# A recurrent chain beside an attention layer: chunks walked back and forth, five blocks more held in place

## The chip, the cores and the metric

The kernel runs on all 8 cores of one Trainium2 chip, one program for all of them. The time is the device time in microseconds of the slowest core. The profile shows one execution on its slowest core, core 5.

## The reference

```python
xn = layernorm(x)                                        # x: 4 x 1024 x 1024, fp32
s  = causal_attention(xn)                                # 32 query heads, 8 key heads of 32, with rope, then @ wo.T
x_norm  = layer_norm(xn, in_gamma, in_beta)
thought = x_norm[:, -1, :] @ agg_w + agg_b               # ONE row of 1024 for each batch
for _ in range(4):
    t = gelu(layer_norm(thought, pn_gamma, pn_beta) @ d1_w + d1_b)     # 1024 -> 4096, exact gelu
    thought = thought + (t @ d2_w + d2_b)                              # 4096 -> 1024
broadcast = thought @ bc_w + bc_b
out = layer_norm(xn + sigmoid(xn @ gate_w + gate_b) * broadcast, out_gamma, out_beta)
return x + s * silu(out)
```

## The kernel before

Two cores share a batch; each owns 512 of its 1024 rows. The program of each engine is written out by hand along one list of **slots**: `("x", t)` transposes a tile of x; `("k", block, e, part)` and `("q", pair, e, part)` are half products of the key and query projections (12 matmuls each); `("v", j)` and `("g", c, i)` are products for values and gate (24 matmuls); `("s", g, u)` is one of 20 score units of key head g, so 160 in all, which are followed by three `("tail", i)`; `("o", c, i)` and `("o7",)` make the output projection; `("end", i)` holds what is left. The main weights are read in chunks of 1 MB into one buffer, `raw` (later two, `raw_o`): ScalarE copies their high part (L706), VectorE their low part (L842). W_K is the first chunk and the first of the query chunks, W_Q0, the next.

Beside this runs the **chain**, the computation on one row that ends in `broadcast`. Its matrices are 136 uses of blocks of 1 MB. One use is a **burst**: four matmuls with one column as weights, in four column groups of the array (L1129; the trace shows eight matmul records for each), into the bank `cp`. Four bursts of d1 make one of four chunks of 1024 columns; ScalarE copies `cp` to `fsb` (L716), a **sel** of four small matmuls turns the row into columns (L1140), VectorE adds the bias. After the fourth chunk one gelu runs over all 32 columns (L721), then the 16 bursts of d2 add up in `cp`, and one sum and one sel follow. Between the steps stand a mean, a variance and a normalisation.

A planner, `place_chain`, puts each burst, sel or statistic into a half of a slot: it adds up costs (`SLOT_US`, `BURST_US`, `LOAD_US` and the rest) and moves on when the next piece is not due yet. Each engine executes what its slot holds, in order, so a piece that waits holds up all behind it on its engine.

SyncE issues nearly all loads, in slot order. The blocks go through a **ring** of four places of 1 MB, `ring`; a place is loaded again when its burst is done (`ring_used`). Three blocks, the last of d2, stay in `kept` for the whole run. So 124 + 3 blocks are read.

The end: from `AGAIN_AT`, the slot after the broadcast is there, x is read again; VectorE and GpSimd work through four tiles (`Z_AT`, L1008 to L1015), then the product with s and the sum with x (L888, L889), and SyncE stores.

## Time and profile before

| | us |
|---|---|
| median of 2 runs | 680.91 (679.3 to 682.52) |
| the profiled execution | 680.62 |
| its span on core 5, the slowest | 678.8 |
| spans of the 8 cores | 665.9 to 678.8 |

The profiled execution is 0.3 us below the median, and its time is 1.8 us more than its span. TensorE is busy for 87% of the span, the 16 DMA engines for 84%, VectorE 45%, GpSimd 32%, ScalarE 28%. The granted TensorE clock is 0.91 of full speed on this core.

### The profile page before, as it was taken

What the parts mean: (1) busy time and instruction counts of PE and PEld (TensorE: products, weight loads), DVE (VectorE), ACT (ScalarE), POOL (GpSimd) and SP (SyncE); (2) the same over time, 40 slices, a digit from 0 to 9 for tenths busy, and PEclk for the clock granted to TensorE, in tenths of its full rate; (3) what the DMA queues carried; (4) which work ended last, traced back from release to release, by engine and by line L of the source; (5) the groups of instructions that cost most, each with busy time, mean ns of one, the idle gap of its engine ahead of it and who ended that gap; (6) DMA issues with size and microseconds to landing.
All of it is one profiled execution on the core that took longest, in us unless ns stands there. A gap on an engine that the chain in (4) does not pass through costs nothing.

```text
span 678.8 us, 9180 instructions; the slowest of 8 cores (665.9 to 678.8 us)
## 1 busy us (share of the span) xinstructions
PE 589.5 (87%) x3597; PEld 308.0 (45%) x3597; DVE 303.0 (45%) x606; ACT 190.2 (28%) x303; POOL 219.0 (32%) x143
## 2 busy tenths in 40 slices
PE   3698999999999999977898979899998987499960
PEld 3554434343377677742342434233433332157960
DVE  5751303213120244313666554565656601355997
ACT  4540202111021111002342433444233454253310
POOL 3401101001010000010735638284717393543354
PEclk9798899989989999996997978799598979699985
DMA  8999999969979999999875998799299969997103
GB/s 252 318 323 341 305 333 271 283 195 250 277 212 291 274 322 342 300 247 302 259 211 153 309 301 270 221 320 314 122 271 360 335 245 304 303 331 246 63 1 124
DMA packets 30747, 178.22 MB, mean 263 GB/s; under 512 B 4080, under 2 KB 4976, under 8 KB 11760
## 3 DMA queue, kind: packets, MB, share of 16 engines
q1 hardware_dynamic: 30448, 177.56, 84.0%
q8 instruction: 29, 0.48, 0.3%
q14 instruction: 14, 0.11, 0.1%
q10 hardware_dynamic: 256, 0.07, 0.0%
HBM read 169.16 MB, written 8.39 MB: 262 GB/s over the span
## 4 chain that ended last, share of the span: by engine, by line
PE 64%; DMA 14%; DVE 11%; issue 6%; POOL 3%; ACT 2%; DVEq 0%; ACTq 0%; POOLq 0%
PE pb L1033 26%; PE cp L1129 18%; DMA ring<-in_chain_w 9%; PE pa L1047 6%; PE pb L1091 5%; PE pb L1058 4%; DMA raw<-in_main_w 3%; PE tp L1140 2%; DMA kept<-in_x 2%; DVE junk L872 1%; DVE mxa L879 1%; PE pb L1072 1%; POOL rstd L604 1%; DMA qs<-mt 1%; PE pb L1094 1%
## 5 line engine op out<-in xcount | busy, mean ns | idle before, releaser
L766 ACT ACTIVATE pr<-pb 128x512 f32<-128x512 f32 (+1 forms) x160 | 86.0, 555 | 164.2 <-PE pb L1091 94.1
L1033 PE MATMUL pb<-xt,hl 128*128 128x512 f32 x288 | 120.1, 573 | 0.6 <-DVE xt L836 0.6
L593 POOL TENSOR_TENSOR acc<-acc,pr 128x1536 f32<-128x1536 f32 (+5 forms) x48 | 102.5, 2135 | 17.4 <-ACT pr L766 14.3
L872 DVE CUSTOM_DVE_ANT_0 junk<-pa,mask_q 128x256 bf16<-128x256 f32 (+1 forms) x128 | 67.1, 555 | 85.9 <-PE pa L1047 79.9
L1129 PE MATMUL cp<-ring,t_in 128*1 128x512 f32 x576 | 82.0, 643 | 9.5 <-DMA ring<-in_chain_w 5.2
L1033 PEld LDWEIGHTS pb<-xt,hl 128*128 128x128 f32 x288 | 57.7, 210 | 62.2 <-issue 57.1
L1033 PEld LDWEIGHTS pb<-hl,xt 128*128 128x128 f32 x576 | 73.2, 198 | 26.7 <-issue 22.1
L1033 PE MATMUL pb<-hl,xt 128*128 128x256 f32 x576 | 79.6, 292 | 2.1 <-DVE rt L858 1.7
L1091 PE MATMUL pb<-qs,ks 97*128 97x512 f32 (+1 forms) x160 | 73.6, 473 | 7.4 <-DMA qs<-mt 5.8
L1047 PE MATMUL pa<-ks,qs 96*128 96x512 f32 (+1 forms) x192 | 72.2, 424 | 7.4 <-DVE mxa L872 4.1
L1129 PE MATMUL cp<-ring,h_in 128*1 128x512 f32 x416 | 59.0, 645 | 13.4 <-DMA ring<-in_chain_w 13.4
L1091 PEld LDWEIGHTS pb<-qs,ks 97*128 97x128 f32 x160 | 32.3, 205 | 79.5 <-issue 51.1
L641 POOL TENSOR_TENSOR r<-rt,r 128x1024 fp32r<-128x1024 f32 x6 | 14.4, 2396 | 140.3 <-ACT r L751 140.3
L870 DVE TENSOR_REDUCE mxa<-pa 128x1 f32<-128x512 f32 x64 | 42.7, 687 | 20.6 <-PE pa L1047 19.6
L1058 PE MATMUL pb<-pr,v_sb 128*32 128x64 f32 (+7 forms) x512 | 49.1, 460 | 0.2 <-ACT pr L766 0.2
L1047 PEld LDWEIGHTS pa<-ks,qs 96*128 96x128 f32 x192 | 36.5, 210 | 26.3 <-DVE mxa L872 12.2
L1033 PEld LDWEIGHTS pb<-hl_o,yt 128*128 128x128 f32 x384 | 46.5, 192 | 4.0 <-issue 3.9
L1033 PE MATMUL pb<-hl_o,yt 128*128 128x256 f32 x384 | 48.1, 285 | 0.0
L858 DVE TENSOR_TENSOR rt<-pb,cs 128x512 f32<-128x512 f32 x24 | 14.9, 682 | 61.9 <-PE pb L1033 61.9
L716 ACT ACTIVATE fsb<-cp 128x512 f32<-128x512 f32 x22 | 13.1, 597 | 91.4 <-PE cp L1129 91.4
L992 DVE RECIPROCAL rinv<-rinv 128x128 f32<-128x128 f32 x32 | 28.1, 919 | 23.8 <-ACT rinv L781 23.8
L842 DVE TENSOR_TENSOR hl<-raw,hl 128x2048 fp32r<-128x2048 f32 x9 | 23.2, 2573 | 21.2 <-ACT hl L706 20.9
(113 smaller groups left out, 507.2 us busy)
## 6 DMA issues: line engine op xcount, KB each, us to landing
ring<-in_chain_w SPq DMA_DIRECT2D x124, 1024.0 KB, 10.1
raw<-in_main_w SPq DMA_DIRECT2D x10, 1024.0 KB, 11.8
qs<-q_scratch SPq DMA_DIRECT2D x24, 256.0 KB, 10.3
kept<-in_x SPq DMA_DIRECT2D x8, 512.0 KB, 7.0
q_scratch<-r SPq DMA_DIRECT2D x8, 512.0 KB, 13.9
raw_o<-in_main_w SPq DMA_DIRECT2D x4, 1024.0 KB, 11.4
kept<-in_chain_w SPq DMA_DIRECT2D x3, 1024.0 KB, 14.5
k_scratch<-r SPq DMA_DIRECT2D x4, 512.0 KB, 15.7
```

What stands on the lines that cost most here:

```text
L593: nc.gpsimd.tensor_tensor(acc[:, :, SUB * j:OWN], acc[:, :, SUB * j:OWN], piece(j), ALU.add).then_inc(add_done, 1)
L766: nc.scalar.activation(piece(j)[:, :, c0:c0 + w], st[n % len(st)][:, 0:REP * w] .rearrange("p (h t) -> p h t", h=REP), ACT.Exp, scale=SCAL ...
L842: nc.vector.tensor_tensor(two, raw_of(w), f32(one), ALU.subtract).then_inc(w2_done, 1)
L858: last = nc.vector.tensor_tensor(rt[:, o, :], banks[e], table[c], ALU.mult)
L870: last = nc.vector.tensor_reduce(top, at_, AX.X, ALU.max)
L872: last = nc.vector.tensor_tensor_reduce(out=junk[:, k % 2, n * w:(n + 1) * w], in0=at_, in1=mask_q[:, 512 - w:512], scale=1.0, scalar=3 * ...
L992: nc.vector.reciprocal(part, part).then_inc(rv_done, 1)
L1033: last = nc.tensor.matmul(bank, lhs[a](k), rhs[c](k), start=(k, a, c) == (0, 0, 0), stop=(k, a, c) == (KT - 1, 1, 0))
L1047: last = nc.tensor.matmul(pa[k % 2][:, m * w:(m + 1) * w], qs[g % 3][0:QR, h, i * P:(i + 1) * P], ks[g % 3][0:QR, k0:k0 + w], start=True, ...
L1058: last = nc.tensor.matmul(yp[h * HD:(h + 1) * HD, q0:OWN], v_sb[:, j, g * HD:(g + 1) * HD], p[:, h, :], start=(j == 0), stop=(j == NJ - 1))
L1091: last = nc.tensor.matmul(bank, ks[g % 3][:, j * P:(j + 1) * P], qs[g % 3][:, :, q0:q0 + w], start=True, stop=not diag)
L1129: last = nc.tensor.matmul(cp[r:r + 1, :], lhs(kh * PARTS + part), place[:, kh, nb * 512:(nb + 1) * 512], start=start, stop=stop)
```

## The change

- **Places.** `kept` has five places, not three, and with the ring they form one set of nine; a block is loaded into the place that comes free first (`place_loads`). `gb`, the buffer of the gate's bias, is gone: the bias is loaded once into a row of `gate` that is free at that time.
- **Order of blocks.** A step no longer does all of d1 and then all of d2. Its order is d1 of chunks 0, 1, 2, d2 of the first, d1 of the last, d2 of the second, third and last. Odd steps walk the chunks backwards, and the 8 blocks of a step's last chunk are held for the next step, which begins with them. Seven blocks are read at the start and two more after the x tiles, 112 in all.
- **Sums.** The gelu runs twice a step, over two chunks each time. d2 no longer adds up in `cp` over 16 bursts: each chunk's four bursts are summed into `f2`, the first by a copy of ScalarE, the other three by an add of VectorE (12 adds in all). d1 goes through `f1`.
- **The planner** has other costs and other rules of when a piece is due. The buffer of the last output chunk moves to ring places 2 and 3, and x is read again into `kept`. The program is built with a smaller scratch for DMA descriptors.

```diff
-PARTS, RING, KEEP = KT // 2, 4, 3
+PARTS, RING, KEEP = KT // 2, 4, 5
+PLACES = RING + KEEP
...
+    _turn = list(range(CH))[::-1 if _step % 2 else 1]
...
-    for _c in range(CH):
-        _new = _bursts(1 + _c)
...
+    for _kind, _n in (("d1", 0), ("d1", 1), ("d1", 2), ("d2", 0), ("d1", 3), ("d2", 1), ("d2", 2), ("d2", 3)):
+        _c, _held = _turn[_n], _n == CH - 1 and _step < STEPS - 1
+        if _kind == "d1":
+            _new = _bursts(1 + _c, None, _step + 2, _held)
+            _sum("f1")
+        else:
+            _new = _bursts(1 + CH + _c, _c, 2 * _step + 1 + _n // 2, _held)
+            _sum("f2", _n > 0)
...
+def place_loads():
+
+    free = [(-1, p) for p in (0, 1, 2, 3, 6, 7, 8, 4, 5)]
+    at, load_of, loads, count = {}, [], [], [0] * PLACES
+    for b, (block, _, _, _, held) in enumerate(BURSTS):
+        if block not in at:
+            after, p = free.pop(0)
+            assert after < b, (b, after)
+            count[p] += 1
+            at[block] = (p, count[p])
+            loads.append((after, p, block, b))
+        load_of.append(at[block])
+        if not held:
+            free.append((b, at.pop(block)[0]))
+    return load_of, loads
...
-START_US, BURST_US, LOAD_US, AFTER_US, LOAD_DELAY_US, SLACK_US, FIRST_LOAD_US = (
...
+START_US, BURST_US, LOAD_US, LANDED_US, SLACK_US = 8.0, 1.1, 3.2, 2.2, 2.5
+AFTER_US = {"start": 1.3, "mean": 1.3, "var": 1.3, "norm": 1.3, "sel": 2.0, "sum": 1.4, "gelu": 3.6}
+FIRST_LOADS = [22.0 + LOAD_US * n for n in range(PLACES)]
...
-            for n in range(RING):
-                load_burst(RING_BURSTS[n])
+            for k in range(PLACES - 2):
+                load_block(k)
...
+                        if n in SUM_OF and SUMS[SUM_OF[n]][2]:
+
+                            dve.wait_ge(ring_used, n + 1)
+                            dve.wait_ge(sum_out, SUM_OF[n])
+                            nc.vector.tensor_tensor(f2[:], cp[:], f2[:], ALU.add).then_inc(sum_out, 1)
```

Where the planner's pieces stand, by the program. Bursts ahead of the first score slot: 56 before, 46 now. From there to the last tail slot: 76 before, 81 now. In the output slots: 4 before, 9 now. Sels in the same three parts: 10, 10 and 1 before; 8, 12 and 1 now. The two bc matmuls stood in `("o", 0, 3)`, now in `("o", 2, 0)`, and the first tile of the end moves from `("o", 1, 1)` to `("o", 2, 1)`. Gelus from the first score slot on: 2 before, 5 now.

SyncE's first loads, before (`kept<-in_x` are x tiles, `raw` is a chunk of the main weights, here W_Q0):

```order
L425 DMA kept<-in_x 128x1024 [waits x_turned] x2
L433 DMA ring<-in_chain_w 128x2048 x4
L428 DMA raw<-in_main_w 128x2048 [waits wk_low]
L433 DMA ring<-in_chain_w 128x2048 [waits ring_used] x3
L433 DMA kept<-in_chain_w 128x2048 [waits x_turned]
L433 DMA kept<-in_chain_w 128x2048 x2
```

The same place now:

```order
L468 DMA kept<-in_x 128x1024 [waits x_turned] x2
L475 DMA ring<-in_chain_w 128x2048 x4
L475 DMA kept<-in_chain_w 128x2048 x3
L471 DMA raw<-in_main_w 128x2048 [waits wk_low]
L475 DMA ring<-in_chain_w 128x2048 [waits ring_used] x4
L475 DMA kept<-in_chain_w 128x2048 [waits x_turned]
L475 DMA kept<-in_chain_w 128x2048
```

Seven blocks now stand ahead of the chunk W_Q0 where four stood. On TensorE, the last x tile before (each tile of x is four rows of transposes) is followed by a burst and the next products:

```order
L1159 MATMUL pb<-ident,kept 128x128 [waits x_low]
L1159 MATMUL pb<-ident,kept 128x128 x3
L1129 MATMUL cp<-ring,t_in 1x512 [waits t_done,ring_in3]
L1129 MATMUL cp<-ring,t_in 1x512 x3
L1033 MATMUL pb<-xt_50,hl 128x512 [waits x_low,wk_low]
```

Now the mean and the variance of the chain's first step stand around it:

```order
L1169 MATMUL tp<-lsum,onesd 128x1 [waits ln_sum,tp_free]
L1195 MATMUL pb<-ident,kept 128x128 [waits x_low,x_norm]
L1195 MATMUL pb<-ident,kept 128x128 x3
L1195 MATMUL pb<-ident,kept 128x128 [waits x_low]
L1195 MATMUL pb<-ident,kept 128x128 x3
L1169 MATMUL tp<-lsum,onesd 128x1 [waits ln_sum,tp_free]
L1076 MATMUL pb<-xt_50,hl 128x512 [waits x_low,wk_low]
```

The second of them waits for a sum that VectorE forms behind its low part of W_Q0. On VectorE near the end, before (`hl_o` are the low parts of the output chunks, `bcast` takes the broadcast):

```order
L944 TENSOR_TENSOR bcast<-tp,bcast 128x512 [waits bc_in,tp_full]
L944 TENSOR_TENSOR bcast<-tp,bcast 128x512 [waits tp_free,tp_full]
L822 BN_STATS bst<-xs_83 128x6 [waits tp_free,xs_in1]
...
L998 TENSOR_SCALAR xs_83<-xs_83,mv,rstd 128x1024 [waits o_rstd]
L842 TENSOR_TENSOR hl_o_77<-raw_o_75,hl_o_77 128x2048 [waits w_high]
L1008 TENSOR_TENSOR gate<-gate,bcast 128x1024 [waits gate_sigmoid,o_x_norm,vec_in]
```

and now:

```order
L1041 TENSOR_SCALAR xs_83<-xs_83,mv,rstd 128x1024 [waits o_rstd]
L937 TENSOR_TENSOR f<-cp,f 128x512 [waits sum_out,ring_used]
L880 TENSOR_TENSOR hl_o_77<-raw_o_75,hl_o_77 128x2048 [waits w_high]
...
L880 TENSOR_TENSOR hl_o_79<-raw_o_76,hl_o_79 128x2048 [waits w_high,t_done]
L987 TENSOR_TENSOR bcast<-tp,bcast 128x512 [waits bc_in,tp_full]
L987 TENSOR_TENSOR bcast<-tp,bcast 128x512 [waits tp_free,tp_full]
L1051 TENSOR_TENSOR gate<-gate,bcast 128x1024 [waits tp_free,gate_sigmoid,o_x_norm,vec_in]
```

The normalisation of x and both low parts now stand ahead of the broadcast, not behind it.

## Rows read from the trace of the kernel before

**Rows 1.** The page: span, TensorE, the DMA queue, loads of blocks

```profile
span 678.8 us, 9180 instructions; the slowest of 8 cores (665.9 to 678.8 us)
PE 589.5 (87%) x3597; PEld 308.0 (45%) x3597; DVE 303.0 (45%) x606; ACT 190.2 (28%) x303; POOL 219.0 (32%) x143
q1 hardware_dynamic: 30448, 177.56, 84.0%
ring<-in_chain_w SPq DMA_DIRECT2D x124, 1024.0 KB, 10.1
```

**Rows 2.** Who waited for whom: us in total, times, longest

```profile
PE cp L1129 <- DMA ring<-in_chain_w: 18.5, 7, 10.0
ACT r L751 <- DMA q_scratch<-r: 26.1, 1, 26.1
```

**Rows 3.** Stages (last columns: granted clock, DMA share, GB/s)

```profile
0.00:70.80 70.80, 49.78 (x246) 33.94 (x247) 34.08 (x78) 24.95 (x30) 18.32 (x36) 0.93 0.96 309
70.80:186.60 115.80, 114.05 (x385) 44.79 (x384) 29.43 (x37) 14.75 (x13) 9.62 (x4) 0.97 0.93 272
186.60:306.40 119.80, 112.80 (x869) 83.96 (x870) 32.45 (x77) 16.32 (x21) 4.84 (x4) 0.97 0.96 284
306.40:600.20 293.80, 257.86 (x1663) 96.80 (x1663) 147.82 (x354) 110.26 (x206) 154.64 (x80) 0.87 0.86 273
600.20:678.80 78.60, 55.02 (x444) 48.53 (x436) 59.26 (x61) 23.91 (x34) 31.62 (x19) 0.87 0.39 135
```

**Rows 4.** Two early stretches (columns as in rows 3)

```profile
25.08:42.85 17.77, 16.79 (x90) 11.64 (x91) 9.05 (x25) 6.88 (x9) 2.92 (x7) 0.86 0.99 325
0.00:42.85 42.85, 25.83 (x127) 19.01 (x128) 25.00 (x60) 19.93 (x24) 15.45 (x34) 0.92 0.93 292
```

**Rows 5.** The chain that ended last, 20 to 60 us: start, us, what

```profile
25.08 17.77 DMA raw<-in_main_w
42.87 1.92 ACT hl L706
44.81 2.29 DVE hl L842
58.87 0.97 PE cp L1129 x8
```

**Rows 6.** Groups of instructions: the sels on TensorE

```profile
L1140 PE MATMUL tp<-picks,fsb 128*128 128x2 f32 x168 | 21.0, 247 | 0.0
```

**Rows 7.** TensorE in order of time: start, us, what, [idle before]

```profile
42.67 1.09 PE L1159 MATMUL pb<-ident,kept 128*128 128x128 f32 x8
52.45 0.35 PE L1135 MATMUL tp<-lsum,onesd 128*128 128x1 f32 x2 [2.37 <-DVE lsum L845]
68.20 1.04 PE L1129 MATMUL cp<-ring,t_in 128*1 128x512 f32 x8 [1.63 <-DMA ring<-in_chain_w]
```

**Rows 8.** The longest wait for a block, on TensorE

```profile
574.89 0.62 PE L1091 MATMUL pb<-qs,ks 97*128 97x512 f32 x2
585.67 1.89 PE L1129 MATMUL cp<-ring,h_in 128*1 128x512 f32 x8 [10.04 <-DMA ring<-in_chain_w]
```

**Rows 9.** Stretches of the attention part (columns as in rows 3)

```profile
372.00:394.00 22.00, 21.47 (x167) 9.82 (x163) 12.79 (x38) 9.72 (x20) 11.59 (x7) 1.00 1.01 293
400.00:413.00 13.00, 12.73 (x60) 5.54 (x60) 3.69 (x14) 3.56 (x7) 5.96 (x4) 0.53 0.91 290
426.00:433.00 7.00, 6.80 (x24) 1.89 (x24) 2.48 (x5) 3.43 (x7) 0.00 (x0) 0.52 0.68 163
473.00:488.00 15.00, 12.99 (x63) 6.56 (x65) 11.38 (x30) 5.25 (x11) 12.73 (x7) 0.64 0.48 196
579.00:589.00 10.00, 3.33 (x17) 0.60 (x17) 4.83 (x11) 0.68 (x2) 5.71 (x4) 0.52 0.99 302
```

**Rows 10.** TensorE: three bursts of the attention part (columns as in rows 7)

```profile
373.37 1.04 PE L1129 MATMUL cp<-ring,t_in 128*1 128x512 f32 x8
399.99 1.88 PE L1129 MATMUL cp<-ring,t_in 128*1 128x512 f32 x8 [3.52 <-DMA ring<-in_chain_w]
419.25 1.04 PE L1129 MATMUL cp<-ring,t_in 128*1 128x512 f32 x8
```

**Rows 11.** Around one gelu, all engines

```profile
545.59 1.28 ACT L721 ACT_TABLE_LOAD   x1
547.13 1.28 ACT L766 ACT_TABLE_LOAD   x1
549.08 0.80 PE L1091 MATMUL pb<-qs,ks 97*128 97x512 f32 x1 [1.58 <-ACT pr L766]
```

**Rows 12.** The end, all engines

```profile
619.46 36.55 PE L1033 MATMUL pb<-hl_o,yt 128*128 128x256 f32 x300
620.06 0.69 DVE L944 TENSOR_TENSOR bcast<-tp,bcast 128x512 f32<-128x512 f32 x1 [1.22 <-PE tp L1145]
628.39 1.21 DVE L1008 TENSOR_TENSOR gate<-gate,bcast 128x1024 f32<-128x1024 f32 x1
637.70 2.28 DVE L842 TENSOR_TENSOR hl_o<-raw_o,hl_o 128x2048 fp32r<-128x2048 f32 x1
```

More of the change, by code:

```diff
@@ L164, in place_chain @@
     chain = [([], []) for _ in SLOTS]
-    now, last, last_burst, used, loaded = START_US, 0.0, -1.0, [], [FIRST_LOAD_US + LOAD_US * n for n in range(RING)]
+    landed = list(FIRST_LOADS)
+    now, last, sums, gelus, dma = START_US, 0.0, 0.0, [], FIRST_LOADS[-1]
     todo = list(GROUPS)
@@ L188, in place_chain @@
             chain[s][half].extend(group)
[L189 to L195 removed]
+            now += BURST_US if name == "burst" else 0.2
+            for a, m in group:
+                if a == "burst":
+                    if m in SUM_OF:
+                        sums = now + AFTER_US["sum"]
+                    for k in LOADS_AFTER.get(m, []):
+                        dma = max(dma, now + 0.3) + LOAD_US
+                        landed.append(dma + LANDED_US)
+                elif a == "sel":
+                    if SELS[m][0] != "d1":
+                        last = now + AFTER_US["sel"]
+                    elif m in HALF_DONE:
+                        gelus.append(now + AFTER_US["gelu"])
+                else:
+                    last = now + AFTER_US.get(a, 0.0)
             if 1 < left > len(todo):
```

208 lines of the change are left out of this document (99 added, 109 removed).

## The prediction

> **What bounds the kernel now.** I read the page first, then the waits, then the stages. On the page TensorE (87%) and the DMA queue (84%) stand close together [rows 1], so the question is which of them ends the other's waits. The list of waits answers: TensorE lost 18.5 us to seven waits for a block, one of them 10 us long [rows 2]. The stages show DMA engines busy for 86 to 96% of the time up to 600 us, and a TensorE that is busy for 257.86 of the 293.8 us of attention at a clock of 0.87 [rows 3]. So more than half of the idle time is not the blocks' fault: TensorE's own work, in program order, sets most of the pace. After 600 us the DMA share is 0.39, and the end is a row of VectorE operations.
>
> **The unit.** The part between 25.08 and 42.85 us moved 325 GB/s with the DMA engines at 0.99 [rows 4], so a block of 1.05 MB takes 3.2 us of a full queue. A burst at full clock is 0.97 us [rows 5]. A sel is 21.0 / 21 = 1.0 us [rows 6].
>
> **Part 1, fewer bytes.** 127 blocks become 112: 15 x 3.2 = 48 us of queue. By itself that buys only the waits. Of the 18.5 us, 1.6 lie at 68.2 us [rows 7] and belong to part 2; 16.9 remain in the attention part. The 10.04 us wait [rows 8] comes about because four places mean four bursts of lead, and between two blocks the queue also carries an output chunk and two tiles of x. Now the loads of the blocks used there are issued eight bursts ahead, at least 20 us. I count all 16.9 as gone; bounds: 10 (only the long one) to 16.9. The waits also cost clock: 400 to 413 us, after a wait of 3.5 us, and 579 to 589 us run at 0.53 and 0.52 where the busy stretch 372 to 394 us has 1.00 [rows 9]. That is 23 us at 1.2 instead of 2.4 GHz. Not all is won back, since matmuls are not the only thing that paces a slot and most of the second stretch is the wait itself. By the program 16 score slots, 7 bursts and a sel lie between the bursts at 373.37 and 399.99 us [rows 10]: 26.6 - 3.5 of wait - 6.8 - 1.0 = 15.3, 0.96 us a slot; 9 slots, 4 bursts (5.6 us) and a sel (1.5) lie from there to 419.25: 12.2, 1.36 a slot. That is 3.6 us for the slots and 2.2 for bursts and sel, and about as much at reduced size after the second wait: I take 8 (bounds 0 and 12). Sum of part 1: -24.9.
>
> **Part 2, the early loads.** Seven blocks stand ahead of W_Q0 where four stood. W_Q0 was issued at 25.08 us, landed 17.77 us later [rows 5] and was on the chain that ended last. Three blocks more put it at 42.8 + 3 x 3.2 = 52.5 us. Behind it in order: ScalarE 1.92, VectorE 2.29 [rows 5], then VectorE forms the sum for the variance, 0.8: 57.4 us. On TensorE the variance now stands right behind the last x tile. Before, that tile ended at 43.8 us [rows 7]; now one burst, one sel and the mean more stand ahead of it, 0.97 + 1.0 + 0.35, so 46.1 us. TensorE waits 11.3 us there. In its place go the 2.37 us at 52.45 and the 1.63 at 68.2 [rows 7]. Net 7.3, and 0.7 for products at half clock behind so long a wait: **+8** (bounds: 4, if other work came ahead of the tile; 11). Queued behind the wait: all products of k, so the first q slot begins at about 84.6 us rather than 70.8, with 13 bursts done instead of 8.
>
> Here a rule speaks against taking the order of landing for granted. What the trace shows: by 42.85 us the queue had moved 292 x 42.85 = 12.5 MB [rows 4]; all that was issued up to and with W_Q0 is 11.8 MB, so at most 0.7 MB of a later block had gone ahead of it. The Trainium skill, "DMA: Bandwidth & Descriptors", section "Queues, rings and completion order", says that each DMA engine takes descriptors in ring order, but that completion is not first in, first out for an issuing engine. By ring order W_Q0 pays for all three blocks (+8); if later transfers could pass, it would be nearer 0. The row fits ring order.
>
> **Part 3, moved bursts.** Ahead of attention 10 bursts and 2 sels fewer, in products that keep TensorE busy for 114.05 of 115.8 us [rows 3], so nothing hides them: -9.7 - 2.0 = **-11.7**. In attention 5 bursts and 2 sels more: 4.9 + 2.0 = **+6.9**. Both lie on TensorE's path.
>
> **Part 4, gelus and sums.** Five gelus fall into attention, not two. Each has two table loads of 1.28 us, and the exp of ScalarE stands still for 2.8 us; at 549.08 us TensorE had waited 1.58 us for it [rows 11], and after the other gelu the clock fell to 0.52 for 7 us [rows 9]. On the other side, the old order left seven score slots without bursts while it waited for the gelu, and the new one fills them. Per gelu 0 to 5 us, I take 2: **+6**. Eight more sums in attention (a burst may not begin before `cp` is read) and VectorE adds of 0.69 us, the price of the add that reads the same width from a bank [rows 12]: VectorE is busy 147.8 of 293.8 us, it covers them mostly; 0.3 us each, **+2.4** (0 to 6).
>
> **Part 5, the end.** The broadcast now comes two output chunks later. Before, TensorE went from 600.2 us to the second bc add at 620.75 [rows 12]: 20.5 us. Now from the end of attention, E: 204 matmuls at 36.55 / 300 = 0.122 us [rows 12] = 24.9, sums of probabilities 1.0, 9 bursts 8.7, a sel 1.0, 1.5 for waits, and 3.7 from the first bc matmul to the last add: E + 40.7. From the broadcast on VectorE is the bound. Before it took from 620.75 to 678.8 = 58.05; of that 7.6 (to 628.39: the x tile and a low part) and 2.3 (637.70, the other low part) now lie ahead of the broadcast [rows 12]: 48.1 is left. So the end takes 88.8 where it took 78.6: **+10.2** (bounds 6 and 14). Where did the cover go? TensorE's bursts in the output slots were hidden behind nothing before either; what is new is that VectorE stands idle until the broadcast.
>
> **Sum.** Start of attention: +8 - 11.7 = -3.7. Attention: -24.9 + 6.9 + 6 + 2.4 = -9.6. End +10.2. Together **-3.1**: 680.6 - 3.1 = 677.5 for an execution like the profiled one, which lies 0.3 us below the median. I say 678. About 2%, 13.6 us, is what this measurement can tell from no change.
>
> **Rivals.**
> - *Attention runs at its dense pace* (faster). If bursts spread evenly keep the clock up, a slot costs 0.96 us as from 373 to 400 us: 163 x 0.96 + 81 x 0.97 + 12 sels + 17 = 264, the 17 being my allowance for the start and for two normalisations, in one of which the clock was at 0.64 [rows 9], instead of 284: 658. For it: the stretch at clock 1.00 [rows 9]. Against: five ScalarE pauses, and the chain still leaves eight or nine slots bare in each normalisation. Half of it is more likely than all.
> - *Transfers pass each other*, so that W_Q0 need not wait for the three blocks: 678 - 8 = 670. The 12.5 MB speak against it [rows 4]. It is the rule on completion order of the page named in part 2.
> - *The stores of q stand behind eight blocks* (slower). ScalarE may write a rope pair only when the last pair's store has landed; it already waited 26.1 us for one [rows 2]. Nine places let up to eight blocks, 25 us, stand ahead of a store, and behind ScalarE's wait stands the high part of the next weight chunk. Today the wait is hidden, since a q pair takes a quarter of 115.8 us [rows 3], 29 us. It decides from the point where store and chunk come later than that; with 5 us for each of three pairs, 678 + 15 = 693. Against: I count some 10 us of room for the second pair.
> - That it would not do what it says can be excluded: 112 loads stand in the program.
>
> **Chances.** My forecast, within a few us: 0.70. Dense pace 0.14, transfers pass 0.06, stores 0.10. The bounds of parts 1, 2, 4 and 5 taken together give about 10 us to either side; with the rivals the range is 663 to 692. Faster by over 2% (below 667.3) takes the dense pace and a little of my own range, 0.16; slower by over 2% (above 694.5) the upper part of the stores and of costly gelus, 0.09; between them 0.75.
>
> **What would show it.** Right: a TensorE wait of 9 to 12 us for VectorE at 46 to 57 us; no wait for a block above 1 us in attention; attention some 10 us shorter; the first L1051 on VectorE 40 us behind the last score unit, and 48 us from there to the end. Wrong: attention below 275 us or above 293, waits for `hl` in the q slots, or waits for blocks after the bursts that follow a held chunk, where the lead is only four bursts.

## The result and the profile after

The changed kernel takes 719.73 us (median of 12 runs, 716.01 to 742.04), the kernel before 682.04 (10 runs): a ratio of 1.057, 95% interval 1.053 to 1.060. It is slower by 5.7%. I had predicted 678, with a range up to 692. Ratios and verdicts compare undisturbed runs alone.

The page of the profile after, on its slowest core, here core 0. It answers to [rows 1], with two lines of its slices (40 of 17.9 us each): the busy share of the DMA engines in tenths, and what they moved:

```profile
span 717.7 us, 9193 instructions; the slowest of 8 cores (705.0 to 717.7 us)
PE 593.3 (83%) x3597; PEld 312.1 (43%) x3597; DVE 323.5 (45%) x618; ACT 199.5 (28%) x313; POOL 219.2 (31%) x143
...
DMA  8999999833777308968594089997329999972202
GB/s 255 311 342 342 333 302 329 264 118 120 232 203 234 129 1 265 330 184 263 172 337 123 1 259 303 342 331 266 107 67 344 349 320 308 350 228 82 96 30 88
...
q1 hardware_dynamic: 27856, 161.83, 69.5%
```

The bytes did fall, from 177.56 to 161.83 MB, and the queue's share from 84.0% to 69.5%. TensorE has the same work (593.3 us). The queue is all but idle (1 GB/s) in two slices, one in the gate products (251 to 269 us) and one in attention (395 to 413 us), and full in five in a row, from 538 to 628 us.

The stages, cut as in [rows 3] (last columns: granted clock, DMA share, GB/s):

```profile
0.00:88.00 88.00, 59.37 (x302) 37.11 (x302) 36.20 (x82) 25.52 (x31) 18.42 (x36) 0.87 0.97 316
88.00:196.60 108.60, 105.96 (x332) 41.73 (x329) 27.82 (x35) 14.95 (x14) 9.66 (x4) 1.00 0.72 230
196.60:304.20 107.60, 100.65 (x773) 80.21 (x774) 33.13 (x77) 14.54 (x18) 4.81 (x4) 0.97 0.61 191
304.20:613.40 309.20, 263.64 (x1715) 101.49 (x1719) 164.62 (x363) 119.92 (x217) 153.02 (x80) 0.85 0.75 241
613.40:717.70 104.30, 63.71 (x484) 51.59 (x476) 61.73 (x63) 24.57 (x33) 33.30 (x20) 0.83 0.40 139
```

Each stage by the median of the eight cores, which the runs below use too (worked out from the traces):

| | start of q | start of attention | attention | end |
|---|---|---|---|---|
| before | 70.9 | 306.4 | 289.4 | 78.6 |
| changed | 85.5 | 301.9 | 307.9 | 101.8 |
| difference | +14.6 | -4.5 | +18.5 | +23.2 |
| predicted | +13.8 | -3.7 | -9.6 | +10.2 |

So the part ahead of attention came out as worked out, and 28 us in attention and 13 in the end did not.

The waits of TensorE and VectorE on core 0 (columns as in [rows 2]). TensorE's waits for blocks are down to 1.3 us, as predicted. Other waits stand in their place (`bst` takes the statistics of an x tile, `pr` the exps, `yt` the input of the output products):

```profile
PE cp L1163 <- DMA ring<-in_chain_w: 1.3, 2, 1.1
DVE bst L860 <- DMA xs<-in_x: 21.0, 2, 11.5
PEld pb L1101 <- ACT pr L804: 17.7, 16, 11.5
PE pb L1076 <- POOL yt L651: 8.5, 1, 8.5
```

What they are is read in order of time. SyncE's issues around 573 us (xs are the x tiles that the end needs):

```profile
571.22 1.36 SPq L475 DMA_DIRECT2D kept<-in_chain_w  x2
572.62 0.65 SPq L471 DMA_DIRECT2D raw_o<-in_main_w  x1
573.32 1.29 SPq L565 DMA_DIRECT2D xs<-in_x  x2
```

And the loads issued from 572 to 600 us, with the median from issue to landing in the last column:

```profile
kept<-in_chain_w SPq DMA_DIRECT2D x5, 1024.0 KB, 30.8
ring<-in_chain_w SPq DMA_DIRECT2D x4, 1024.0 KB, 32.1
raw_o<-in_main_w SPq DMA_DIRECT2D x1, 1024.0 KB, 19.5
xs<-in_x SPq DMA_DIRECT2D x2, 512.0 KB, 22.7
```

On the chain that ended last the x tiles stand twice (start, us, what; the first row is W_Q0, for later):

```profile
25.11 27.94 DMA raw<-in_main_w
...
573.32 21.45 DMA xs<-in_x
594.79 1.30 DVE bst L860 x2
...
614.68 20.56 DMA xs<-in_x
635.26 1.30 DVE bst L860 x2
637.72 1.24 POOL yt L651
```

And this is TensorE, with the idle time ahead of each row in brackets, then one row each of ScalarE and VectorE:

```profile
601.56 1.30 PE L1101 MATMUL pb<-pr,v_sb 128*32 128x320 f32 x8 [11.21 <-ACT pr L804]
606.74 1.89 PE L1163 MATMUL cp<-kept,h_in 128*1 128x512 f32 x8 [3.89 <-issue]
...
639.00 5.49 PE L1076 MATMUL pb<-hl_o,yt 128*128 128x256 f32 x24 [8.53 <-POOL yt L651]
```

```profile
600.39 0.63 ACT L823 ACTIVATE yt<-yc 128x512 fp32r<-128x512 f32 x1 [12.37 <-POOL yc L646]
605.97 0.68 DVE L937 TENSOR_TENSOR f<-cp,f 128x512 f32<-128x512 f32 x1
```

An x tile issued at 573.3 us lands at 594.8. VectorE waits for it in order, and its reciprocal of the sums stands behind the work on the tile; GpSimd's product `yc` waits for the reciprocal, ScalarE's copy `yt` for `yc`, and the next exps stand behind that copy on ScalarE. So TensorE stands still for 11.2 us. The 3.9 us that follow end with VectorE's add L937 of the chain, which stands behind the normalisation of the second tile. At 635 us the second pair of tiles holds up `yt` once more: 8.5 us. Together 23.6 us on core 0; the 11.2 and the 8.5 together, 19.7 here, are 10.8 to 17.9 on the other cores.

A further wait stands at the start of attention:

```profile
311.37 1.19 PE L1090 MATMUL pa<-ks,qs 96*128 96x256 f32 x4 [5.29 <-issue]
```

The profile names nothing that TensorE waited for, but a tile of k, issued behind three blocks, lands at 311.28 us (by the trace), 0.1 us before the row. Over the cores this wait is 5.7 us (median), against 1.8 in the kernel before.

### The profile page after: what moved, and what is told of

Same layout as the page of the kernel before. It is cut to its first block, busy times and chain, and to the rows that moved or that the text cites. A ratio compares the mean times of both kernels' runs of the same rounds, so it can differ in the third digit from the quotient of the medians.

```text
span 717.7 us, 9193 instructions; the slowest of 8 cores (705.0 to 717.7 us)
## 1 busy us (share of the span) xinstructions
PE 593.3 (83%) x3597; PEld 312.1 (43%) x3597; DVE 323.5 (45%) x618; ACT 199.5 (28%) x313; POOL 219.2 (31%) x143
## 3 DMA queue, kind: packets, MB, share of 16 engines
q1 hardware_dynamic: 27856, 161.83, 69.5%
## 4 chain that ended last, share of the span: by engine, by line
PE 63%; DMA 15%; DVE 11%; issue 5%; POOL 4%; ACT 1%; SPq 0%; DVEq 0%; POOLq 0%
PE pb L1076 28%; PE cp L1163 16%; DMA xs<-in_x 6%; PE pa L1090 5%; PE pb L1134 5%; DMA raw<-in_main_w 4%; PE pb L1101 4%; DMA qs<-q_scratch 2%; PE tp L1176 2%; DVE mxa L917 2%; DMA qs<-mt 2%; DVE junk L910 2%; DMA kept<-in_x 1%; DVE bst L860 1%; POOL rstd L640 1%
## 5 line engine op out<-in xcount | busy, mean ns | idle before, releaser
L1090 PE MATMUL pa<-ks,qs 96*128 96x512 f32 (+1 forms) x192 | 73.7, 433 | 16.8 <-DVE mxa L910 8.0
L1134 PE MATMUL pb<-qs,ks 97*128 97x512 f32 (+1 forms) x160 | 75.2, 483 | 5.9 <-DMA qs<-mt 5.8
L1076 PE MATMUL pb<-hl,xt 128*128 128x256 f32 x576 | 76.8, 290 | 3.2 <-DVE rt L896 2.7
L1076 PE MATMUL pb<-hl_o,yt 128*128 128x256 f32 x384 | 51.7, 295 | 8.5 <-POOL yt L651 8.5
L1101 PE MATMUL pb<-pr,v_sb 128*32 128x64 f32 (+7 forms) x512 | 48.8, 459 | 11.2 <-ACT pr L804 11.2
L1076 PEld LDWEIGHTS pb<-hl_o,yt 128*128 128x128 f32 x384 | 49.0, 200 | 17.7 <-POOL yt L651 9.5
L908 DVE TENSOR_REDUCE mxa<-pa 128x1 f32<-128x512 f32 x64 | 42.7, 687 | 26.5 <-PE pa L1090 25.5
L1090 PEld LDWEIGHTS pa<-ks,qs 96*128 96x128 f32 x192 | 37.6, 216 | 35.3 <-DVE mxa L910 15.8
L1163 PE MATMUL cp<-kept,t_in 128*1 128x512 f32 x336 | 47.9, 652 | 0.6 <-DVE t_in L948 0.6
L1163 PE MATMUL cp<-kept,h_in 128*1 128x512 f32 x264 | 35.9, 617 | 3.9 <-issue 3.9
L1163 PE MATMUL cp<-ring,t_in 128*1 128x512 f32 x240 | 33.7, 635 | 1.9 <-DMA ring<-in_chain_w 1.3
L1163 PE MATMUL cp<-ring,h_in 128*1 128x512 f32 x248 | 35.2, 641 | 0.0
L753 ACT ACTIVATE f<-cp 128x512 f32<-128x512 f32 x22 | 13.2, 598 | 77.7 <-PE cp L1163 77.7
## 6 DMA issues: line engine op xcount, KB each, us to landing
kept<-in_chain_w SPq DMA_DIRECT2D x62, 1024.0 KB, 11.3
ring<-in_chain_w SPq DMA_DIRECT2D x50, 1024.0 KB, 11.7
q_scratch<-r SPq DMA_DIRECT2D x8, 512.0 KB, 11.2
```

What stands on the lines that cost most here:

```text
L908: last = nc.vector.tensor_reduce(top, at_, AX.X, ALU.max)
L1076: last = nc.tensor.matmul(bank, lhs[a](k), rhs[c](k), start=(k, a, c) == (0, 0, 0), stop=(k, a, c) == (KT - 1, 1, 0))
L1090: last = nc.tensor.matmul(pa[k % 2][:, m * w:(m + 1) * w], qs[g % 3][0:QR, h, i * P:(i + 1) * P], ks[g % 3][0:QR, k0:k0 + w], start=True, ...
L1101: last = nc.tensor.matmul(yp[h * HD:(h + 1) * HD, q0:OWN], v_sb[:, j, g * HD:(g + 1) * HD], p[:, h, :], start=(j == 0), stop=(j == NJ - 1))
L1134: last = nc.tensor.matmul(bank, ks[g % 3][:, j * P:(j + 1) * P], qs[g % 3][:, :, q0:q0 + w], start=True, stop=not diag)
L1163: last = nc.tensor.matmul(cp[r:r + 1, :], lhs(kh * PARTS + part), place_of(p)[:, kh, nb * 512:(nb + 1) * 512], start=part == 0, stop=part ...
```

## Why the queue was full there

It could have worked ahead. SyncE asks for two blocks at 166.00 us; the first landed 4.8 us later (by the trace), and TensorE takes it at 214.41:

```profile
166.00 6.95 SPq L475 DMA_DIRECT2D kept<-in_chain_w  x2
```

```profile
214.41 1.23 PE L1163 MATMUL cp<-kept,h_in 128*1 128x512 f32 x8
```

By the same reading the blocks of bursts 20 to 33 lay in place for 30 to 57 us before their burst. The planner has its bursts stand where its own clock says that the block will be there, and this clock counts 2.9 us for a q slot; the trace shows 108.6 / 16 = 6.8 us with its burst, and 5.7 for its products alone. Once all nine places are filled or held, nothing more can be loaded. So the chain falls behind: its last normalisation ends at 530 us, against 487 before. The last step and the broadcast need 28 blocks that are not held. One of them is there by then; the other 27, the output chunks and the x tiles have to come from there on, all at once:

```profile
502.00:540.00 38.00, 34.41 (x215) 14.15 (x214) 25.11 (x57) 13.34 (x26) 20.99 (x13) 0.82 0.34 102
540.00:613.40 73.40, 55.61 (x414) 19.05 (x418) 26.54 (x37) 32.55 (x56) 38.32 (x20) 0.86 0.99 330
```

The DMA engines are busy for 0.34 of the 38 us up to 540, and for 0.99 of the 73 us behind. That it is the full stretch that costs, and not the order of the transfers in it, is what the first runs had to tell; I expected the opposite.

## The experiments

All times are medians in us; ratios are to the kernel before, measured beside each run, with their 95% interval; stages are medians of the eight cores, as above.

| run | time | ratio | attention | end |
|---|---|---|---|---|
| changed | 719.7 | 1.057 | 307.9 | 101.8 |
| e1 x tiles on another queue | 721.4 | 1.059 (1.048 to 1.069) | 301.1 | 108.8 |
| e2 lead, seen by the planner | 714.6 | 1.049 (1.043 to 1.055) | 285.1 | 127.1 |
| e3 four blocks ahead of W_Q0 | 721.7 | 1.058 (1.051 to 1.065) | 307.2 | 101.3 |
| e4 no adds | 721.9 | 1.059 (1.051 to 1.067) | 307.3 | 106.5 |
| e5 slot costs as measured | 714.1 | 1.051 (1.046 to 1.055) | 277.6 | 83.9 |
| e6 the same, kernel before | 716.6 | 1.055 (1.050 to 1.060) | 284.8 | 83.7 |
| e7 nothing held | 727.2 | 1.071 (1.066 to 1.076) | 321.6 | 102.0 |
| e8 no gelu | 718.7 | 1.057 (1.051 to 1.062) | 310.5 | 101.3 |
| e9 lead, bursts in place | 720.3 | 1.057 (1.051 to 1.063) | 306.9 | 102.9 |
| e10 broadcast back | 695.3 | 1.019 (1.012 to 1.026) | 305.7 | 78.8 |
| e11 distribution of before | 695.2 | 1.019 (1.012 to 1.026) | 289.8 | 83.5 |
| e12 e11 with lead | 700.7 | 1.031 (1.021 to 1.041) | 296.7 | 84.1 |
| e13 e10 with x queue | 692.8 | 1.013 (1.009 to 1.017) | 297.3 | 79.6 |
| e14 e10, nothing held | 713.7 | 1.042 (1.036 to 1.049) | 319.9 | 79.3 |
| e15 e13 with an early part | 711.2 | 1.038 (1.032 to 1.044) | 305.5 | 84.7 |
| e16 e11 with x queue | 696.1 | 1.018 (1.015 to 1.022) | 292.2 | 83.8 |
| e17 e10, late low part | 699.9 | 1.026 (1.022 to 1.030) | 310.1 | 79.3 |
| e18 three edits and own costs | 674.9 | 0.986 (0.982 to 0.990) | 279.8 | 81.7 |

**Backlog or full queue: e1, e2, e9.** The x tiles go to ScalarE's queue, at the same places:

```diff
-                    for i in XS_ORDER[:2]:
-                        sp.dma_start(xs[i], x_own(i)).then_inc(xs_in[i], 16)
+                if slot in (("s", KV - 1, 1), ("o", 0, 0)):
...
+                        act.dma_start(xs[i], x.rearrange("(o s) d -> o s d", s=SHARE)[i * P:(i + 1) * P, 0, :]
+                                      ).then_inc(xs_in[i], 16)
```

> The changed kernel, but the four x tiles of the output part (xs) are loaded by ScalarE's queue, not by SyncE's, at the same places of the program. Backlog theory: in the changed kernel these tiles stood behind seven or eight blocks in one queue and landed 21 to 24 us after issue; VectorE waited 11.5 and 9.6 us for them in order, and TensorE 11.2 + 3.9 us (for exp, behind GpSimd) and 8.5 us (for yt). With a queue of their own they land within 8 us, these waits go, and some 5 us of half clock behind them: 719.7 - 23.6 - 5 = about 691. Rival, a full set of DMA engines: the tiles share the 16 engines with the blocks whatever their queue, land 15 us or more after issue, and the time stays above 712.

No gain, and yet the edit did its work. The loads issued from 565 to 625 us of its slowest core, then ScalarE and VectorE:

```profile
kept<-in_chain_w SPq DMA_DIRECT2D x10, 1024.0 KB, 27.9
ring<-in_chain_w SPq DMA_DIRECT2D x8, 1024.0 KB, 26.5
xs<-in_x ACTq DMA_DIRECT2D x4, 512.0 KB, 15.0
raw_o<-in_main_w SPq DMA_DIRECT2D x2, 1024.0 KB, 26.7
```

```profile
647.85 1.91 ACT L735 ACTIVATE hl_o<-raw_o 128x2048 fp32r<-128x2048 f32 x1 [16.33 <-DMA raw_o<-in_main_w]
```

```profile
624.94 1.29 DVE L860 BATCH_NORM_STATS2 bst<-xs 128x6 f32<-128x512 f32 x2 [0.23 <-DMA xs<-in_x]
```

The x tiles pass the blocks, VectorE's waits for them are at most 2.3 us, attention is 7 us shorter. What stands behind is an output chunk: it lands late instead, and the end is 7 us longer. A full queue has one last transfer, whichever it is. The second way was a limit on the lead:

```diff
-for _k, (_after, _, _, _) in enumerate(LOADS):
+LEAD = 4
+for _k, (_after, _, _, _b) in enumerate(LOADS):
-    LOADS_AFTER.setdefault(_after, []).append(_k)
+    LOADS_AFTER.setdefault(max(_after, _b - LEAD - 1) if _k >= PLACES else _after, []).append(_k)
```

> The changed kernel with the loads held back: a block is asked for at most five bursts before its own, though its place is free earlier. Backlog theory: four blocks or so stand ahead of an x tile instead of seven or eight, it lands after 12 us instead of 21, and the two waits of VectorE shrink from 11.5 and 9.6 to under 3 us each: 719.7 - 17 = about 703; q and k loads come sooner too. Rival, lead is needed: the ring waits of the kernel before (15 us) come back with a lead of four, and the time is 715 or more. Rival, the depth does not matter: 719, with the x tiles as late as before.

This edit moved two things. The planner reads the same table, so 17 bursts stood in the output slots, not 9: attention 23 us shorter, the end 25 longer. It says nothing about the lead. Repeated with the table changed only after the planner had run:

> The changed kernel with every burst in its place, but SyncE asks for a block at most five bursts before its own, though the place is free earlier (the run with label e2 had let the planner see this, which moved eight bursts into the output slots). Backlog theory: loads that others wait for (q and k of a head, x tiles, output chunks) stand behind eight or nine blocks that nobody needs yet; behind five they land 10 us sooner: the waits for x tiles and yt fall from 20 us to 8: 719.7 - 15 = 705. Rival, the queue is simply full from 540 to 640 us, whatever the order in it: within 4 us of 719.7. Rival, the lead is needed: waits for blocks of over 10 us appear and it is slower than 725.

720.3, as the rival had it. The waits of its slowest core show the exchange:

```profile
PE cp L1166 <- DMA ring<-in_chain_w: 7.8, 3, 6.8
PE cp L1166 <- DMA kept<-in_chain_w: 7.6, 4, 2.6
DVE bst L863 <- DMA xs<-in_x: 4.9, 2, 4.5
```

VectorE's 21.0 us of waits for x tiles became 4.9, and 15.4 us of TensorE's waits for blocks took their place, 12.6 of them between 573 and 599 us. In the full stretch not the order in the queue costs the time, but what is asked of it there. Ahead of that stretch the shorter lead did help: the wait of 5.7 us at the start of attention is gone on all cores, and burst 80 begins at 439.0 us, not 446.2 (medians, by the trace). At burst 120 the run is 4 us behind the changed kernel (579.9 against 575.6).

**The small terms: e3, e4, e8.**

```diff
-            for k in range(PLACES - 2):
+            for k in range(4):
                 load_block(k)
...
                     load_w(PREP[s - 1] + 1)
+                    if PREP[s - 1] == W_K:
+                        for k in range(4, PLACES - 2):
+                            load_block(k)
```

> The changed kernel with four blocks, not seven, ahead of the chunk W_Q0; the other three are loaded right behind it. Theory of the prediction: W_Q0 lands 9.6 us sooner, TensorE's wait of 8 to 11 us for VectorE between 46 and 57 us goes to 2 us at most, and the first q slot begins 7 to 8 us earlier; all of it arrives at the end: 719.7 - 7.5 = 712. Rival: the bursts 4 to 6 now wait for their blocks as long as they did for the sum: 718 or more.

In e4 VectorE's add of L937 is taken out, and ScalarE's copy of L753 runs for those chunks too:

```diff
-                    if name == "burst" and n in SUM_OF and not SUMS[SUM_OF[n]][2]:
+                    if name == "burst" and n in SUM_OF:
...
-                            nc.vector.tensor_tensor(f2[:], cp[:], f2[:], ALU.add).then_inc(sum_out, 1)
```

> The changed kernel without the twelve adds of VectorE: ScalarE copies the second, third and fourth chunk's sum over the first instead (the addition of the chunks is left out, so the row that comes out is another). Theory of the prediction: VectorE covers the adds, they cost 2.4 us in all: 717. Rival: VectorE stands in each add's wait for the burst on TensorE while row maxima queue behind, and TensorE's 20 us of waits for mxa are theirs: mxa waits fall to about 10 us as in the kernel before, and the time to 709.

```diff
-                        nc.scalar.activation(h_in[:, c:c + 2 * KT], hpre[:, c:c + 2 * KT], ACT.Gelu).then_inc(h_done, 1)
+                        nc.scalar.activation(h_in[:, c:c + 2 * KT], hpre[:, c:c + 2 * KT], ACT.Copy).then_inc(h_done, 1)
```

> The changed kernel with a copy in the place of each gelu, so without its two table loads (the gelu is left out, the row that comes out is another). Theory of the prediction: 2 us for each of the five gelus in attention, 719.7 - 10 = 710. Rival: ScalarE's pauses are hidden by work of TensorE that does not need it, since the trace names no wait of over 0.3 us behind the first four gelus: 718 or more.

In e8 a copy stands where the gelu was. None of the three is faster beyond its interval. Nor is time won early and lost again in the full stretch: burst 104, the first of the last step that is not held, begins at 538.4, 537.8 and 538.8 us in e3, e4 and e8, at 533.6 in the changed kernel (medians, by the trace). In e3 half of the wait for W_Q0 is left, and a block is late in the place of the other half:

```profile
52.43 0.35 PE L1172 MATMUL tp<-lsum,onesd 128*128 128x1 f32 x2 [4.37 <-DVE lsum L886]
68.13 1.89 PE L1166 MATMUL cp<-kept,t_in 128*1 128x512 f32 x8 [3.21 <-DMA kept<-in_chain_w]
```

**When the chain runs: e5, e6, e10, e11.** First the planner's costs were set to what the trace shows:

```diff
-SLOT_US = {"x": 3.2, "k": 3.0, "q": 2.9, "v": 2.5, "g": 2.7, "s": 0.95, "tail": 0.3, "o": 2.6, "o7": 1.3}
+SLOT_US = {"x": 3.2, "k": 3.0, "q": 5.6, "v": 3.1, "g": 3.2, "s": 1.1, "tail": 0.3, "o": 2.6, "o7": 1.3}
```

> The changed kernel, with four of the planner's costs set to what its trace shows for a slot without its burst: q 5.6 us where 2.9 stood, v 3.1 for 2.5, g 3.2 for 2.7, a score slot 1.1 for 0.95. By the program 76 bursts then stand before attention (46 before this edit), 60 in it, none in the output slots, and the broadcast is back in the fourth output slot. Late-chain theory: in the changed kernel the blocks of bursts 20 to 33 lay landed for 30 to 57 us, because the planner's clock ran short; the chain fell behind, and its last step asked for 28 blocks together with the output chunks and x in a queue that was full from 540 to 640 us. Placed on time, the waits of 23.6 us and their half clock go and the end takes 79 us again: 719.7 - 23.6 - 8 - 13 = about 675, with the queue at 0.8 or less near 600 us. Rival, one place of lead: eight of nine places are held in each normalisation, so the blocks behind a held chunk come late wherever the chain stands; over 15 us of waits for blocks appear and the time stays above 700.

> The kernel before with the same four costs (68 bursts before attention, not 56; 68 in it; none in the output slots). Late-chain theory: here the queue was at 0.93 to 0.97 up to attention, so twelve more blocks can't be had there: TensorE waits for blocks some 15 to 20 us in the q, v and g slots, and has those waits less in attention: 681, within 8 us. Rival, the placement alone is worth the gain whatever is held: 665 or less.

Both expected times fell. In e5 the end is back at 83.9, but attention begins at 343.3, 41 us later, and is only 30 shorter, with 21 bursts fewer. In its last part TensorE has nothing left to put between the scores and waits for GpSimd's sums, and for a q block that stands behind others:

```profile
PE pa L1090 <- DMA qs<-q_scratch: 12.6, 1, 12.6
PE pb L1115 <- POOL acc L629: 12.1, 3, 7.3
```

In the kernel before the same costs move 12 bursts ahead of attention and cost 36 us (680.9 to 716.6). Attention begins 34 us later there and is 5 us shorter (medians). About 12 of the 34 us are bursts, and 12 are waits for blocks, as the expectation had it: 13.6 us ahead of attention on its slowest core, 1.6 before. The clock is lower in the q, v and g slots as well, 0.94 against 0.98 and 0.99. That a burst costs less in attention, since it covers waits for other engines, fits both runs but is not shown by itself. "As early as its block allows" is no better a rule than the one the change had. The next run changes one number:

```diff
-SLOT_US = {"x": 3.2, "k": 3.0, "q": 2.9, "v": 2.5, "g": 2.7, "s": 0.95, "tail": 0.3, "o": 2.6, "o7": 1.3}
+SLOT_US = {"x": 3.2, "k": 3.0, "q": 2.9, "v": 2.5, "g": 2.7, "s": 1.1, "tail": 0.3, "o": 2.6, "o7": 1.3}
```

> The changed kernel with one cost of the planner raised, a score slot from 0.95 to 1.1 us. By the program the 46 bursts before attention stay; 90 then stand in it (81 before this edit), none in the output slots, and the broadcast is back in the fourth output slot. Theory of the prediction: the end gives back its 10 us and more, since nine bursts leave it, and attention takes about 9 more with TensorE busy anyway: 719.7 - 23 + 9 = 706. Rival, the squeeze moves along: the last step still asks for 28 blocks beside x and the output chunks, now earlier, and attention takes the stalls: 718 or more.

Nine bursts leave the output slots for attention, the 46 ahead of it stay. By the program nearly all others in attention move too, by up to 20 slots: burst 116 stands in `("s", 6, 2)`, not `("s", 7, 2)`, and burst 104 begins at 499.9 us, not 533.6 (medians). The time goes from 719.7 to 695.3, the largest effect of a single edit. The end falls from 101.8 to 78.8, and attention is no longer for nine bursts more, with 66.5 us of it at 1.2 GHz, not 89.8. The rival of 718 falls, but a stall is left, of the same kind as before:

```profile
DVE bst L860 <- DMA xs<-in_x: 10.3, 1, 10.3
```

```profile
599.65 1.88 PE L1163 MATMUL cp<-kept,t_in 128*1 128x512 f32 x8 [14.79 <-DVE t_in L979]
```

e11 has `"q": 3.6` in that line besides, and e12 the lead of e9:

> As the run with the broadcast moved back, and a q slot costed at 3.6 us, not 2.9: 55 bursts before attention (56 in the kernel before), 81 in it (76 before), none in the output slots. This is the distribution of the kernel before with the loads of the changed one. Late-chain theory: with the chain on its old schedule and 15 loads fewer the time is that of the kernel before less some waits, plus the early wait for W_Q0: 680 to 690. Rival, backlog: x tiles, q and k still stand behind eight blocks and TensorE's stalls of 20 us stay wherever the chain stands: 700 or more.

> The same, and each block is asked for at most five bursts before its own. Backlog theory: 10 us or more below the run without this limit, at 680 or less. Rival, the full queue alone: no difference over 3 us between the two. Rival, lead is needed: slower than without the limit, with waits for blocks over 10 us.

With nine more bursts ahead of attention (e11) it is 16 us shorter, begins 12 later, and the end is 5 longer: nothing won over e10. So nine bursts are not free in attention either: e11 has nine fewer there than e10. A shorter lead costs 5 us here.

**What is left: e13, e16, e14.** The same x queue as in e1, on e10 and e11:

> The run with the broadcast moved back (695.3), and the x tiles loaded by ScalarE's queue. There x tiles still landed 25.7 us after issue and VectorE's wait of 10.3 us for them held up the last sum of the chain, so that TensorE stood still for 14.8 us. Full-queue theory: with the chain earlier, no output chunk stands behind the blocks any more at that place, so the wait has nowhere to go: 695.3 - 14 = 681. Rival, the wait moves to an output chunk again, as it did with the chain late: 692 or more.

> The run with the distribution of the kernel before (695.2), and the x tiles on ScalarE's queue. Full-queue theory: its waits for exp and yt (4.6 and 3.5 us) and for the low part of an output chunk go in part: 688. Rival: these are GpSimd's own work, no longer hidden by bursts, and stay: 694.

e13 is the better of the two, but by 2.5 us, not 14: in place of the one wait of 14.8 us core 0 has four for blocks, 1.4 to 2.0 us each, since the last step still fills the queue. e16 gains nothing.

> The run with the broadcast moved back (695.3), same places of all bursts, and nothing held: 136 loads instead of 112. If the saved bytes become worth their queue time once the chain is on time, it is 15 us slower or more (710). If they are worth as little as with the chain late (7.5 us for 24 blocks), it is 703.

This and e7 (the same edit on the changed kernel) give the price of holding the blocks:

```diff
 CHAIN, END_US = place_chain()
+BURSTS = [(b_, s_, p_, n_, False) for b_, s_, p_, n_, _ in BURSTS]
+LOAD_OF, LOADS = place_loads()
...
```

> The changed kernel, same order and same places of all bursts, but nothing is held: the eight blocks of each step's last chunk are read again, 136 loads instead of 112. Late-chain theory: the bytes that the change saves are not on the path; the 24 loads fall into stretches in which the queue was idle (0.61 to 0.72 busy from 88 to 400 us), and the last step begins with as many blocks in place as before: 720, within 5 us. Rival, the bytes carry the time: 24 x 3.2 = 77 us more queue, of which half arrives at the end: 750. Rival, holding costs lead: with nine free places the last step's loads start earlier and the time falls to 700.

Reading 24 blocks more costs 7.5 us with the chain late and 18.4 with it earlier; by the ratios to the kernel before, 9.8 and 15.8 us (1.071 less 1.057, and 1.042 less 1.019), where 24 x 3.2 = 77 us of queue are at stake. The intervals leave each some 4 to 7 us either way, so that both are above nothing, but the two are not told apart.

**The early part and a last try: e15, e17, e18.**

e15 has e3's edit, the x queue, `"q": 3.6`, and the first block costed 6 us later:

```diff
-FIRST_LOADS = [22.0 + LOAD_US * n for n in range(PLACES)]
+FIRST_LOADS = [28.0 + LOAD_US * (n + 0 * (n > 3)) for n in range(PLACES)]
```

> The run with the broadcast moved back and the x tiles on ScalarE's queue, and at the start four blocks ahead of W_Q0, three behind it, the first blocks costed 6 us later (the variance of the first step then stands in the first k slot behind the x tiles, not in front of it) and a q slot at 3.6 us (50 bursts before attention). Theory of the prediction: the wait of 10.7 us for VectorE at 47 us goes and nothing late takes its place: 8 us under the run with the x tiles alone. Rival, as when only the four blocks were moved (721.7, no gain): the bursts behind wait for their blocks instead, no gain over 2 us.

> The run with the broadcast moved back (695.3), where only ScalarE's high part and VectorE's low part of W_Q0 stand three slots later, in the third k slot from the end of them, behind the statistics of the chain's first step. Theory of the prediction: VectorE no longer stands in the wait for W_Q0 while the sum for the variance queues behind it, TensorE's 10.5 us wait at 47 us goes, and 8 us of it arrive at the end: 687. Rival: the bursts behind wait for their blocks instead, as in the run with four blocks ahead of W_Q0; 694 or more.

```diff
-PREP, STORE = {1: W_K, SLOTS.index(("x", NJ - 2)): W_K + 1}, {}
+PREP, STORE = {1: W_K, SLOTS.index(("k", 1, 0, 0)): W_K + 1}, {}
```

e17 takes TensorE's wait of 10 us away, and the same time goes to a block that has not landed:

```profile
48.68 0.35 PE L1169 MATMUL tp<-lsum,onesd 128*128 128x1 f32 x2 [1.08 <-DVE lsum L883]
69.11 1.89 PE L1163 MATMUL cp<-kept,t_in 128*1 128x512 f32 x8 [9.54 <-DMA kept<-in_chain_w]
```

The first q slot begins at 86.0 us there, 85.5 in the changed kernel, 87.0 in e3. In e15 it begins at 81.3, with 12 bursts ahead of it, not 13, but attention is reached 11 us later than in the changed kernel, with four bursts more ahead of it, and the time is 711.2, 18 us above e13. One loss can be seen on its slowest core:

```profile
91.73 1.06 ACT L792 ACTIVATE r<-rt 128x1024 fp32r<-128x1024 f32 x1 [19.92 <-DMA k_scratch<-r]
```

```profile
93.37 1.84 PE L1179 MATMUL tp<-picks,f 128*128 128x2 f32 x8 [8.26 <-issue]
```

ScalarE waits for a store of k that took 19.3 us to land among the blocks; its copy of `cp` stands behind that wait, and TensorE's sel behind the copy. That is the mechanism of the third rival. Which of e15's edits brings it about, and where the rest of the 18 us goes, stays open.

> That late low part, the x tiles on ScalarE's queue, and planner costs of 3.1 us for a q slot and 1.02 for a score slot: 47 bursts before attention, 85 in it, 4 in the output slots with the broadcast in the fourth, as in the kernel before. Full-queue theory: four bursts in the output slots cover the waits for yt and the low part (5 us) and the last step asks for its blocks over a longer stretch: 692.8 - 8 - 3 = 682, level with the kernel before. Rival: every burst that leaves attention shows in the end, as nine did: 692 or more.

674.9, 1.4% faster than the kernel before (0.982 to 0.990, so under the 2% that count as a change here) and 6.7% faster than the changed one (0.986 / 1.057), from the same number of loads. Its last two stages, on its slowest core:

```profile
305.40:591.30 285.90, 259.05 (x1760) 98.83 (x1760) 150.08 (x368) 119.57 (x217) 155.50 (x81) 0.92 0.85 271
591.30:673.10 81.80, 56.77 (x428) 50.30 (x428) 59.86 (x58) 24.03 (x33) 30.88 (x19) 0.85 0.36 117
```

The clock of attention is 0.92, not 0.85, and of the stalls in the end 3.5 us for yt are left (by the trace). e18 differs from e13 (692.8) in the late low part, which alone won nothing in e17, and in two planner costs of 0.2 and 0.08 us. These move one burst ahead of attention and four into the output slots, and shift most of the others: burst 112 stands in `("s", 6, 5)`, not `("s", 5, 19)`. Nearly all of the 18 us lie in attention (279.8 against 297.3). TensorE is idle for 23.2 us of it, not 33.6; the wait for k and q at its start, 5.6 us in e13, is under 2 us on every core; and 35.7 us, not 59.3, run at 1.2 GHz (medians, by the trace). I can't say which edit made how much of that; the lesson is rather how steep the time is in the placement.

## Why the prediction was wrong

**Part 2, early loads (+8), and the moved bursts ahead of attention (-11.7): right in their sum, half right in the reason.** On core 0 TensorE waited 10.28 us for VectorE (11.3 predicted), here TensorE in order of time:

```profile
57.93 0.56 PE L1169 MATMUL tp<-lsum,onesd 128*128 128x1 f32 x2 [10.28 <-DVE lsum L883]
```

and the chunk took 27.94 us to land, from 25.11 to 53.1 us (52.5 predicted): the three blocks were paid in full. The Trainium skill, "DMA: Bandwidth & Descriptors", section "Queues, rings and completion order", says that each DMA engine takes the descriptors of a ring in their order; the 27.94 us agree with it. But neither e3, which takes away half of the wait, nor e17, which takes away nearly all, makes the q slots begin earlier. The queue is at 0.97 up to 88 us; 13 bursts need their blocks by then, and if TensorE does not wait for W_Q0 it waits for them.

**Part 1, fewer bytes (-24.9): the step that failed.** "I count all 16.9 as gone": as waits for blocks they are gone, and nothing of it reached the end. I took a wait for a block as a thing that fewer bytes remove, and did not ask when the queue would carry the bytes that remain. The saved time fell to stretches where the queue then idled (0.61 and 0.72 busy), and the last step, begun later, asked for its blocks beside the output chunks and the x tiles. TensorE's idle time in attention, which I had falling, rose from 34.5 to 45.0 us (medians): the two waits behind the x tile (11.2 and 3.9 on core 0) and the longer one for k at the start (5.7 for 1.8) took the place of the 16.9. I knew that "two tiles of x" share the queue and had 10.04 us of wait there as evidence; I took the tiles for what delays the blocks and never looked at them as what is delayed. e7 and e14 give the size: 7.5 to 18.4 us for 24 blocks. The clock term (-8) failed too, and makes some 11 of the 28 us that attention missed by: 89.8 us of attention ran at 1.2 GHz, not 66.7, and TensorE's busy time rose from 254.5 to 264.1 us (medians), where the moved bursts and sels at full clock are 6.9 and the clock was to take off some 8.

**Part 5, the end (+10.2): the right mechanism, half the size.** Measured +23.2. In e10, which takes nine bursts and the broadcast back out of the output slots, the end is 23.0 us shorter. On core 0 the broadcast's second add ends at 667.6 us, 54.2 behind the end of attention, where I had 40.7: the term of 1.5 for waits was mis-sized, since the wait for yt alone is 8.5. From there VectorE takes 50.1 us (48.1 predicted):

```profile
666.90 0.69 DVE L987 TENSOR_TENSOR bcast<-tp,bcast 128x512 f32<-128x512 f32 x1 [1.22 <-PE tp L1181]
```

I also took a burst in attention at its 0.97 us, wherever it stands. Nine more of them with an earlier chain left attention as long as it was (e10), and nine fewer than there made it 16 us shorter (e11): the price goes by where they stand.

**Part 4, gelus (+6) and adds (+2.4): too dear.** Without them (e8, e4) the time is 718.7 and 721.9. The intervals allow some 4 us each. That TensorE had other work under them is the likely reason. One add was not covered: the 3.9 us ahead of burst 124, which are gone in e4, though its time is no shorter for it.

**The rivals.** None was the right one. The third had the mechanism, transfers behind eight blocks, but at the stores of q and at 15 us; in the changed kernel it struck the x tiles and, as far as the landing tells, the k tile at the start of attention, in e5 and e14 the q blocks of a head (12.6 and 15.1 us), and in e15 a store of k. A shorter lead (e9) helps at the start of attention and not in the full stretch. The second fell with W_Q0, which landed 10.2 us later than in the kernel before. "Attention at its dense pace" (264 us) occurred in no run. e18 has 279.8 us for 85 bursts, which is 289.4 - 9.6, the length that I had forecast for the changed kernel's 81. That length is chance at least in part, as the terms of part 4 in it were too dear and the bursts are others.

**Shown and not shown.** Shown: that an earlier chain in attention, with the broadcast back in the fourth output slot, gives back 24.5 us (e10), though not what its parts are worth, as one cost moves them all; that in the full stretch the order in the queue does not matter (e1, e9); that the held blocks are worth something, within wide bounds (e7, e14); that leaving out gelus or adds wins nothing (e8, e4). That the chain was late because of the planner's short clock is read from the trace; the runs only show that placements of the same bursts range from 695 to 720 us (changed, e5, e10, e11), earlier not always being better (e5, e6). No run takes the low clock of attention away by itself. Open: which edit makes e18 18 us faster than e13, and why e15 loses more than its 8 us.

## What to carry to other kernels

Fewer bytes shorten a kernel only in stretches where the queue is full, so ask of each such stretch what it still has to carry; an average share of 84% or 70% says nothing about it. Before taking a wait as gone, name the next thing in the same queue and who waits for that in order. Where filler work is placed by hand or by a planner, its place can be worth more than its amount: here one planner cost made 24.5 us, and 24 blocks more to read 7.5 to 18.4. Keep it out of the stretch behind which the last chain of another engine begins, and try more than one placement, as neither the earliest nor the latest was best here.

## What the hardware showed

- Transfers of another engine's queue pass a backlog: in e1 x tiles issued by ScalarE landed after 15.0 us (median), while blocks issued by SyncE in the same stretch took 26.5 to 27.9. They are not free of it either: with little else in the queue such a tile took 4.9 us (issued at 610.0 us in e10, by its trace).
- A full queue gave 330 GB/s over 73 us on core 0.
- The granted clock was low for longer where TensorE was idle for longer: in the changed kernel 89.8 us of attention ran at 1.2 GHz, not 2.4, with 45.0 us idle; before, 66.7 with 34.5; in e18, 35.7 with 23.2 (medians of the cores, by the trace).
- A store among blocks took as long as a load there: in e15 a store of k issued by SyncE at 72.4 us landed 19.3 us later, and ScalarE waited 19.9 us for it.
